# The receptance product ahead of the first value product, and the difference of neighbouring tokens on VectorE

## The chip, the cores and the metric

The kernel runs on one core of a Trainium2 chip. The metric is the device time of one execution in microseconds (us), the median of several runs. Engines are named as in the profile: PE is TensorE's matmul, PEld its weight load, DVE VectorE, ACT ScalarE, POOL GpSimd, SP SyncE.

## What is computed

Four layers work one behind the other on 4 sequences of 1024 tokens with 256 channels. The change lies in the third, of which this is the part that matters:

```python
h = rmsnorm(x, ln1_w)
sh = shift(h)                      # the token before, zero at a sequence's start
xk = h * time_mix_k + sh * (1 - time_mix_k)      # xv, xr alike
k, v = xk @ W_key, xv @ W_value
r = sigmoid(xr @ W_recept)
wkv = wkv_scan(k, v, w, u)         # out = (a + e^(u+k) v) / (b + e^(u+k)), a running sum over the tokens
x = x + r * wkv @ W_out
h = rmsnorm(x, ln2_w)
sh = shift(h)
xk = h * time_mix_k2 + sh * (1 - time_mix_k2)
xr = h * time_mix_r2 + sh * (1 - time_mix_r2)
k2 = square(relu(xk @ W_key2))     # 1024 wide
r2 = sigmoid(xr @ W_recept2)
return x + r2 * (k2 @ W_value2)
```

The first layer is a gated recurrence, the second a feed-forward net, and the fourth sends each token to 2 of 8 experts. Their gate product (x @ Wg.T), the choice of the two largest logits and the place of each token in its expert's list are worked out inside the third layer's stage.

## The kernel before

The program has three stages with a barrier between them. The middle one (about 850 to 1345 us of the span) does the third layer. The 4096 tokens are taken in 8 blocks of 512 tokens (`NBLK`, `BLK`), two blocks to a sequence. Nothing is scheduled by a tool: each engine has its own program, written out by hand, and semaphores (`c_...`, `r_...`) order them. Products are made from high and low parts: a value is rounded to a high part on ScalarE, the rest is its low part, and each product is three matmuls (high-high, low-high, high-low) per 128 input channels.

The middle stage is a pipeline over the blocks. While a block is in its second half, the first half of the next one is prepared, and the finished block ahead of it is routed. In the turn of block i TensorE does, in this order:

- `out_product(i)`: wkv times W_out (L1111, weights w_out).
- `kvr_products(i + 1, 0)`, `transpose_mid(i)`, `kvr_products(i + 1, 1)`: key, value and receptance products of the next block (L1083, input hT), with the transposes of the normalized block (L1077, h2n) between them.
- `second_half(i)`: eight key pieces of 128 channels (`keys2`, L1083, input xk), eight value products that follow them one by one (`values2`, L1152, input k_hi and k_lo, accumulated over all eight in two banks), the receptance product (`recept2`, L1111, input xr_hi and xr_lo), and, for block i - 1, the transposes, the gate product (`route_gate`, L1175) and the rank product (`route_rank`, L1182, L1184).

A key piece goes from PSUM through ScalarE (relu kf, L1291; its square rounded to the high part k_hi, L1295; its square in full, kg, L1298) to GpSimd, which subtracts for the low part k_lo (L1037). `values2(b, k)` waits for that k_lo. There are three k_hi and k_lo buffers (`KS`), so ScalarE's L1295 of piece m waits for the value product of piece m - 3, and the two banks of the key pieces make `keys2(b, m)` wait for the relu of piece m - 2.

The inputs of the second half come so: ScalarE writes h2T, the normalized block with channels on the partitions (L1282, two instructions, one for each 128 channels), with one column ahead of it for the token before. GpSimd subtracts neighbouring columns, d2 (L1021, `h2_step`; the trace calls the tile d). VectorE makes mixf = d2 * mix + h2T shifted (`mix`, L1557), first for the keys, later for the receptance. ScalarE rounds it (L1287, xk_hi and xr_hi). The low part of the keys' input is made on VectorE (xk_lo, L1561), that of the receptance on GpSimd (xr_lo, `mix_r_low`, L1026).

GpSimd's order in the turn of block i is: the residual sum of block i - 1 (L1006), `h2_step(i)`, `mix_r_low(i)`, then eight k_lo with two sums for the next block's scan among them, then the scatter of block i - 2's rows (eight indirect transfers, L1013). VectorE's order ahead of the first `mix` is: the gated product, x1 and its statistics, the statistics of block i - 1, the start of the next block's scan, `block_done(i - 1)` (L1525 and the tiny shift_x, L1527). Behind it come xk_lo, the second `mix`, the scans (L1462, L1464), quotients (L1468 to L1475) and at the end of the block `top2` of block i - 1 (L1580 to L1588, the last being chosen), which needs the gate product, `wkv_low` (rw_lo, L1479), `h_low` and `ranks_in` (taken, L1594). The next `out_product` waits for rw_lo and for taken. On ScalarE the copy xtT (L1325), which the gate product needs, stands behind the k_hi and kg of piece 6, and the sigmoid of the receptance product (L1305) behind those of piece 4.

## Time and profile before

| | us |
|---|---|
| median of 3 runs | 1847.99 |
| lowest and highest | 1844.36, 1854.27 |
| the profiled execution | 1854.08 |
| its span | 1852.3 |

The profiled execution is one of its own, 6.1 us above the median. All rows come from it. In a row of the timeline the first number is the start in us from the beginning of the span, the second is the duration, and in brackets stands how long the engine was idle ahead of it and whose instruction ended that. Matmuls are pipelined: one row's duration is longer than the distance to the next start, and the distance is what it costs in a row of them.

The turns of the blocks begin with the first matmul of the out product: at 905.79, 956.90, 1012.51, 1066.74, 1121.16, 1175.20, 1229.25 and 1283.04 us. The periods of blocks 0 to 6 are 51.1, 55.6, 54.2, 54.4, 54.0, 54.1 and 53.8 us.

### The profile page before, as it was taken

To read this page: it belongs to the slowest core of one execution; us is meant where nothing else is said; L and a number is where in the kernel's file an instruction comes from. 1 tells how busy PE (TensorE), PEld (TensorE's weight loads), DVE (VectorE), ACT (ScalarE), POOL (GpSimd) and SP (SyncE) were. 2 spreads that over 40 slices of the span, in tenths; PEclk is the share of its full clock that TensorE was granted. 3 is DMA by queue.
4 is the path that set the end of the run, shared out by engine and by line. 5 is a ranking of instruction groups with operands and counts; after the bars stand their busy time and mean duration, and the time that the engine had idled before them with its cause. 6 is when DMAs were issued, how large, how long until landed. Compare 5 with 4: busy or idle time off the path is not lost. (4 is left out here: it accounts for less than half of the span.)

```text
span 1852.3 us, 27440 instructions
## 1 busy us (share of the span) xinstructions
PE 1556.0 (84%) x8341; PEld 1241.4 (67%) x8378; DVE 1237.8 (67%) x2990; ACT 824.3 (44%) x1317; POOL 505.5 (27%) x427
## 2 busy tenths in 40 slices
PE   2498999999998989994599999997619999999960
PEld 2387877777786878873488877786515666666640
DVE  6656556575656666524789999999445666666648
ACT  4444435253534443414366866666513333333323
POOL 0011203030302121312244455556531111111123
PEclk8699999999999999997799999999858999999985
DMA  7110303020212121113000011112357111111127
GB/s 287 35 53 2 110 2 101 12 87 25 73 39 73 39 65 47 56 44 131 1 6 18 26 44 47 35 35 98 106 174 325 49 48 49 48 49 48 43 93 293
DMA packets 69317, 135.04 MB, mean 73 GB/s; under 512 B 9144, under 2 KB 46320, under 8 KB 65952
## 3 DMA queue, kind: packets, MB, share of 16 engines
q1 hardware_dynamic: 61760, 100.59, 16.0%
q0 software_dynamic: 6528, 17.97, 2.7%
q10 hardware_dynamic: 864, 14.16, 1.8%
q8 instruction: 120, 1.97, 0.5%
q14 instruction: 45, 0.37, 0.1%
HBM read 77.79 MB, written 54.89 MB: 72 GB/s over the span
## 5 line engine op out<-in xcount | busy, mean ns | idle before, releaser
L423 PE MATMUL bank<-ha_hi,h1w 128*128 128x512 f32 x512 | 200.7, 392 | 9.6 <-DVE ha_lo L711 9.6
L423 PE MATMUL bank<-hb_lo,h2w 128*128 128x512 f32 x512 | 200.4, 391 | 2.0 <-issue 2.0
L423 PE MATMUL bank<-hb_hi,h2w 128*128 128x512 f32 x512 | 200.8, 392 | 0.0
L423 PE MATMUL bank<-ha_lo,h1w 128*128 128x512 f32 x512 | 199.4, 389 | 0.0
L560 ACT ACTIVATE f<-bank,vecs 128x512 f32<-128x512 f32 x128 | 87.2, 689 | 235.9 <-PE bank L423 228.2
L1855 POOL DMA_INDIRECT expert_rows<-y,dest_i x72 | 69.0, 959 | 352.7 <-ACT y L1986 352.7
L1907 PE MATMUL bank<-experts,xT_hi 128*128 x288 | 163.2, 567 | 0.0
L423 PE MATMUL bank<-yt_hi,w 128*128 128x512 f32 x256 | 110.0, 430 | 41.9 <-issue 34.5
L354 POOL TENSOR_SCALAR o<-o,mv,r2a 128x256 f32<-128x256 f32 x32 | 40.6, 1280 | 379.4 <-ACT r2a L528 379.4
L1969 ACT ACTIVATE xT_hi<-bank 128x256 fp32r<-128x256 f32 x72 | 27.6, 384 | 215.3 <-PE bank L1881 186.4
L423 PEld LDWEIGHTS bank<-ha_hi,h1w 128*128 128x128 f32 x512 | 96.1, 188 | 32.3 <-DVE ha_lo L711 12.6
L1908 PE MATMUL bank<-experts,xT_lo 128*128 x288 | 114.5, 398 | 0.0
L1037 POOL TENSOR_TENSOR k_lo<-kg,k_hi 128x512 fp32r<-128x512 f32 x64 | 90.6, 1416 | 79.2 <-ACT kg L1298 78.6
L423 PEld LDWEIGHTS bank<-hb_lo,h2w 128*128 128x128 f32 x512 | 96.7, 189 | 22.3 <-issue 2.4
L423 PEld LDWEIGHTS bank<-hb_hi,h2w 128*128 128x128 f32 x512 | 96.7, 189 | 19.9
L423 PEld LDWEIGHTS bank<-ha_lo,h1w 128*128 128x128 f32 x512 | 96.1, 188 | 19.6
L2029 DVE CAST xT_bf<-bank 128x256 bf16<-128x256 f32 x72 | 30.6, 424 | 114.8 <-ACT xT_hi L1969 114.8
L423 PE MATMUL bank<-yt_lo,w 128*128 128x512 f32 x256 | 106.8, 417 | 0.0
L1932 PE MATMUL bank<-experts,hTe_hi 128*128 x288 | 104.9, 366 | 0.0
L1909 PE MATMUL bank<-experts,xT_bf 128*128 x252 | 99.0, 393 | 0.0
L345 POOL CAST piece_hi<-piece 128x512 fp32r<-128x512 f32 x48 | 35.4, 738 | 224.9 <-DMA piece<-in_m_dram 224.9
L544 ACT ACTIVATE act<-bank,vecs 128x512 f32<-128x512 f32 x64 | 44.0, 688 | 114.3 <-PE bank L423 114.2
(399 smaller groups left out, 4593.8 us busy)
## 6 DMA issues: line engine op xcount, KB each, us to landing
experts<-expert_weights ACTq DMA_DIRECT2D x6, 2304.0 KB, 22.2
piece<-in_m_dram SPq DMA_DIRECT2D x48, 256.0 KB, 2.9
expert_weights<-piece_hi SPq DMA_DIRECT2D x48, 256.0 KB, 2.0
rows<-routed_rows SPq DMA_DIRECT2D x72, 130.0 KB, 2.0
fy<-expert_rows SPq DMA_DIRECT2D x8, 1024.0 KB, 14.5
expert_weights<-piece_lo SPq DMA_DIRECT2D x48, 128.0 KB, 2.0
routed_rows<-fill SPq DMA_DIRECT2D x41, 130.0 KB, 2.4
experts<-expert_weights SPq DMA_DIRECT2D x2, 2304.0 KB, 12.2
```

The source lines that it names most:

```text
L345: nc.gpsimd.tensor_copy(piece_hi[:, :], piece[:, :]).then_inc(w_hi, 1)
L354: last = nc.gpsimd.tensor_scalar(o2[:, t, :], o2[:, t, :], mv2[:, t, 0:1], r2a[:, t:t + 1], SUB, MUL)
L423: last = mm(dst[:, :], a, y, start=n == 0, stop=n == 2 * n_k - 1)
L544: fn(act2[:, m % 2, :], ff[2 * (m % 2)][:, :], ACT.Silu, scale=vec("w1_s", m)).then_inc(s_silu, 1)
L560: fn(f2[:, m % 2, :], ff[m % 4][:, :], ACT.Gelu, scale=vec(scale, m)).then_inc(s_out, 1)
L1037: nc.gpsimd.tensor_tensor(k2[1][:, m % KS, :], kg[:, m % 2, :], k2[0][:, m % KS, :].bitcast(fp32), SUB).then_inc(c_k2lo, 1)
L1855: nc.gpsimd.indirect_dma_start(expert_out, bass.IndirectOffsetOnAxis(ap=dest_i[:, u:u + 1], axis=0), y4[u][:, :], None).then_inc(e_sc[u], 16)
L1907: mm(dst[:, :], hi[:, c, :], w, start=False, stop=False)
L1908: mm(dst[:, :], lo[:, c, :], w, start=False, stop=False)
L1909: last = mm(dst[:, :], bf[:, c, :], w_low, start=False, stop=c == DC - 1)
L1932: mm(dst, hi[:, c, :], w, start=False, stop=False)
L2029: cp(bf[:, :, :], src)
```

## The change

Two things are moved; no instruction is added or removed in all, and none changes its form. On TensorE the 24 matmuls of `recept2` go from behind key piece 3 to behind key piece 2, ahead of value product 0. The two subtractions of `h2_step` go from GpSimd to VectorE, between `block_done(i - 1)` and the first `mix(i)`; their waits for the transposes (`c_t2`) and for h2T (`c_h2`) go with them.

```diff
@@ pool
-            def h2_step(b):
-                pool.wait_ge(c_t2, b * DC + DC)
-                for c in range(DC):
-                    pool.wait_ge(c_h2, b * DC + c + 1)
-                    nc.gpsimd.tensor_tensor(d2[:, c, :], h2T[:, c, 1:BLK + 1], h2T[:, c, 0:BLK], SUB).then_inc(c_d2, 1)
...
             for i in range(NBLK):
                 if i >= 1:
                     residual_add(i - 1)
-                h2_step(i)
                 mix_r_low(i)
@@ pe, second_half
                 keys2(b, 2)
+                recept2(b)
                 values2(b, 0)
                 keys2(b, 3)
-                recept2(b)
                 keys2(b, 4)
@@ dve
+            def h2_step(b):
+                dve.wait_ge(c_t2, b * DC + DC)
+                for c in range(DC):
+                    dve.wait_ge(c_h2, b * DC + c + 1)
+                    tt(d2[:, c, :], h2T[:, c, 1:BLK + 1], h2T[:, c, 0:BLK], SUB).then_inc(c_d2, 1)
...
+                    h2_step(i)
                     mix(i, (0, 1))
```

On TensorE, at the end of key piece 2 of a block (matmuls of xk) and behind it, there stood the first matmuls of value product 0 (input k_hi, k_lo):

```order
L1083 MATMUL bank<-xk_hi,w_k_hi 128x512
L1083 MATMUL bank<-xk_hi,w_k_lo 128x512
L1083 MATMUL bank<-xk_lo,w_k_hi 128x512
L1152 MATMUL bank<-w_v_hi,k_hi 128x256
L1152 MATMUL bank<-w_v_lo,k_hi 128x256
L1152 MATMUL bank<-w_v_hi,k_lo 128x256
```

and now there stand those of the receptance product (input xr_hi, xr_lo), with the value product behind its 24 matmuls:

```order
L1076 MATMUL bank<-xk_hi,w_k_hi 128x512
L1076 MATMUL bank<-xk_hi,w_k_lo 128x512
L1076 MATMUL bank<-xk_lo,w_k_hi 128x512
L1104 MATMUL bank<-w_r_hi,xr_hi 128x256
L1104 MATMUL bank<-w_r_lo,xr_hi 128x256
L1104 MATMUL bank<-w_r_hi,xr_lo 128x256
```

The first matmul that waits for a k_lo has moved 24 matmuls back. The line numbers of the changed kernel are lower by 7 here, since `h2_step` left GpSimd's program ahead of it.

On VectorE, between the end of `block_done(0)` and the second `mix(1)` (d is the difference, o the output of block 0), the order was:

```order
L1525 SCALAR_TENSOR_TENSOR o_4628<-o_4628,rootC,xb_4607 128x256 x4
L1527 TENSOR_TENSOR shift_x_64<-mvC,rootC 128x4
L1557 SCALAR_TENSOR_TENSOR mixf<-d_4614,vecs,h2T 128x512 x2
L1534 BN_STATS bnC<-o_4628 128x6 x4
L1561 TENSOR_TENSOR xk_lo<-mixf,xk_hi 128x512 x2
L1557 SCALAR_TENSOR_TENSOR mixf<-d_4614,vecs,h2T 128x512 x2
```

and is now:

```order
L1518 SCALAR_TENSOR_TENSOR o_4628<-o_4628,rootC,xb_4607 128x256 x4
L1520 TENSOR_TENSOR shift_x_64<-mvC,rootC 128x4
L1547 TENSOR_TENSOR d_4614<-h2T 128x512 x2
L1556 SCALAR_TENSOR_TENSOR mixf<-d_4614,vecs,h2T 128x512 x2
L1527 BN_STATS bnC<-o_4628 128x6 x4
L1560 TENSOR_TENSOR xk_lo<-mixf,xk_hi 128x512 x2
L1556 SCALAR_TENSOR_TENSOR mixf<-d_4614,vecs,h2T 128x512 x2
```

Two subtractions stand ahead of the first pair of mixf. On GpSimd the row `L1021 ... d` between the residual sum and xr_lo is gone, and nothing else has changed there.

## Rows read from the trace of the kernel before

**Rows 1.** The page: busy time of each engine, share of the span, instructions.
```profile
PE 1556.0 (84%) x8341; PEld 1241.4 (67%) x8378; DVE 1237.8 (67%) x2990; ACT 824.3 (44%) x1317; POOL 505.5 (27%) x427
```
**Rows 2.** Waits, 850 to 1345 us: us in total, times, longest.
```profile
DVE v L1580 <- PE bank L1175: 24.3, 6, 17.7
...
PE bank L1152 <- POOL k_lo L1037: 12.3, 7, 2.2
...
DVE mixf L1557 <- POOL d L1021: 5.1, 2, 3.8
```
**Rows 3.** Timeline of TensorE, the turn of block 4.
```profile
1121.16 0.35 PE L1111 MATMUL bank<-w_out_hi,rw_hi 128*128 128x256 f32 x1 [0.28 <-DVE taken L1594]
...
1147.03 0.40 PE L1083 MATMUL bank<-xk_lo,w_k_hi 128*128 128x512 f32 x1
1149.20 0.36 PE L1152 MATMUL bank<-w_v_hi,k_hi 128*128 128x256 f32 x1 [1.77 <-POOL k_lo L1037]
...
1152.10 0.28 PE L1111 MATMUL bank<-w_r_hi,xr_hi 128*128 128x256 f32 x1
...
1154.93 0.39 PE L1083 MATMUL bank<-xk_hi,w_k_hi 128*128 128x512 f32 x1
...
1167.94 0.73 PE L1175 MATMUL bank<-wg,xtT 128*128 128x8 f32 x6
...
1175.20 0.35 PE L1111 MATMUL bank<-w_out_hi,rw_hi 128*128 128x256 f32 x1 [0.28 <-DVE taken L1594]
```
**Rows 4.** Timeline of ScalarE, second half of block 4.
```profile
1144.66 0.60 ACT L1291 ACTIVATE kf<-bank 128x512 f32<-128x512 f32 x1 [0.78 <-PE bank L1083]
...
1156.80 0.57 ACT L1291 ACTIVATE kf<-bank 128x512 f32<-128x512 f32 x1
1158.00 0.63 ACT L1295 ACTIVATE k_hi<-kf 128x512 fp32r<-128x512 f32 x1 [0.62 <-PE bank L1152]
...
1166.47 1.07 ACT L1325 ACTIVATE xtT<-bank 128x512 f32<-128x512 f32 x2
```
**Rows 5.** Timeline of GpSimd, block 1 (first row) and block 4.
```profile
978.83 4.32 POOL L1026 TENSOR_TENSOR xr_lo<-mixf,xr_hi 128x512 fp32r<-128x512 f32 x2 [6.08 <-ACT xr_hi L1287]
...
1135.40 2.29 POOL L1021 TENSOR_TENSOR d<-h2T 128x512 f32<-128x512 f32 x2 [6.18 <-ACT h2T L1282]
1143.45 3.46 POOL L1026 TENSOR_TENSOR xr_lo<-mixf,xr_hi 128x512 fp32r<-128x512 f32 x2 [5.76 <-ACT xr_hi L1287]
1146.88 2.18 POOL L1037 TENSOR_TENSOR k_lo<-kg,k_hi 128x512 fp32r<-128x512 f32 x1
```
**Rows 6.** Timeline of VectorE, block 4.
```profile
1135.68 1.02 DVE L1527 TENSOR_TENSOR shift_x<-mvC,rootC 128x4 f32<-128x4 f32 x1
1136.72 2.17 DVE L1557 SCALAR_TENSOR_TENSOR mixf<-d,vecs,h2T 128x512 f32<-128x512 f32 x2
...
1169.82 0.19 DVE L1580 TENSOR_REDUCE v<-bank 128x4 f32<-128x32 f32 x1 [1.33 <-PE bank L1175]
```
**Rows 7.** All instructions on the tile mixf: ns at least, median, at most.
```profile
L1557 DVE SCALAR_TENSOR_TENSOR mixf<-d,vecs,h2T x32: 737/740/1515, 922.6 to 1302.6; 128x512 f32<-128x512 f32 x32
...
L1561 DVE TENSOR_TENSOR xk_lo<-mixf,xk_hi x16: 668/676/692, 924.8 to 1301.3; 128x512 fp32r<-128x512 f32 x16
```
**Rows 8.** ScalarE, block 1; windows in blocks 1, 2 (clock is third from last).
```profile
993.82 0.60 ACT L1291 ACTIVATE kf<-bank 128x512 f32<-128x512 f32 x1 [1.46 <-PE bank L1083]
995.29 0.63 ACT L1295 ACTIVATE k_hi<-kf 128x512 fp32r<-128x512 f32 x1 [0.87 <-PE bank L1152]
...
985.00:989.00 4.00, 4.00 (x17) 3.61 (x18) 3.93 (x4) 3.97 (x8) 2.81 (x3) 0.57 0.00 0
...
1041.00:1045.00 4.00, 4.00 (x30) 3.72 (x29) 3.93 (x4) 3.97 (x9) 3.13 (x3) 1.00 0.02 4
```
**Rows 9.** Timeline of TensorE, block 0 and the end of block 6.
```profile
934.73 0.36 PE L1152 MATMUL bank<-w_v_hi,k_hi 128*128 128x256 f32 x1 [0.89 <-POOL k_lo L1037]
...
1281.17 0.18 PE L1182 MATMUL bank<-chosen,upper 128*128 128x8 bf16 x1 [1.25 <-DVE chosen L1588]
```

## The prediction, made before the changed kernel had run

> **What bounds the kernel now.** First the page: TensorE is busy 84% of the span and VectorE 67% [rows 1]. The change touches only the middle stage, about 850 to 1345 us, in which eight blocks of 512 tokens pass. There I read who waited for whom [rows 2]. TensorE's wait for GpSimd's low parts of the squared keys (k_lo) comes 7 times and makes 12.3 us; the VectorE wait on top2's first reduction (v), for the gate product, makes 24.3 us in 6 waits, of which one (block 7, with no next block to prepare) is 17.7, so five of about 1.33. That 1.33 us is the whole spare time of VectorE in a middle block, so VectorE is nearly a bound beside TensorE.
>
> Then one block in order of time, block 4. TensorE's rows [rows 3] run from the out product at 1121.16 to the next one at 1175.20, a period of 54.04 us. The last matmul of the third key piece starts at 1147.03, and the next instruction could stream 0.24 later, at 1147.27; the first value product starts at 1149.20, so 1.93 us are lost. What it waits for is in [rows 5]: GpSimd makes the two low parts of the receptance mix (xr_lo) from 1143.45 to 1146.91 and the k_lo of key piece 0 from 1146.88 to 1149.06. ScalarE [rows 4] is the one to look at next: from relu of piece 0 at 1144.66 its queue runs without idle to relu of piece 4 at 1156.80, waits 0.62 for value product 1 (which frees a k_hi buffer), and runs on to the copy xtT at 1166.47, which ends at 1167.54. The gate product on TensorE starts at 1167.94, top2 on VectorE follows at 1169.82, and its result, through the rank product, lets the next out product go at 1175.20.
>
> **The receptance product moved.** Its inputs were ready at 1146.91, before TensorE was free at 1147.27. It takes 2.83 us (24 matmuls; from 1152.10 to 1154.93, the next key piece [rows 3]). In its new place it covers the wait for k_lo (1149.06): it runs from 1147.27 to 1150.10, and value product 0 with key piece 3 needs 2.9 as before (1149.20 to 1152.10), less about 0.1 for the slow start behind a wait. All three end at 1152.9, where they ended at 1154.93 before: 2.0 us sooner in a block with a wait of 1.77.
>
> Does the end of the block move by 2.0? Not by the rows. Relu of piece 4 had no idle ahead of it, so it stays at 1156.80; only the 0.62 behind it goes, since value product 1 now ends before 1156. Everything behind it on ScalarE up to xtT is packed, so xtT ends at 1167.54 - 0.62 = 1166.92, and the gate product starts 0.07 later, at 1166.99 in place of 1167.94. TensorE will be waiting there: the gain is 0.95 per middle block, and about 1 us of the 2.0 turns into a new wait of the gate product for ScalarE. I take 0.95 for blocks 3, 4 and 5, whose rows are alike. Block 2 waited 0.87 in place of 0.62 for value product 1 on ScalarE, so 1.2. Block 1 has more: there relu 4 itself waited 1.46 and its k_hi 0.87 [rows 8], so ScalarE comes 2.33 sooner, and with the same 0.33 at the gate the gain is 2.66. The 1.46 is there because TensorE ran at the lower of its two levels just after the wait: the granted clock is 0.57 in 985 to 989 us, and 1.00 at the same place of block 2 behind an equally long wait [rows 8]. Since ScalarE decides here too, the gain is the same whether that dip comes again or not. Block 0 routes nothing yet and waited 0.89 [rows 9]; its end hangs on rw_lo of the next block, which leaves about 1.0 us. Block 6: TensorE waited 1.25 us for VectorE's chosen [rows 9], so VectorE decides, and I give it 0.3. Block 7 had no k_lo wait (7 waits in 8 blocks), and moving the product ahead delays key piece 3 by 2.8 us, which uses up ScalarE's idle there: 0.
> Sum: 1.0 + 2.7 + 1.2 + 3 x 0.95 + 0.3 + 0 = 8.0 us.
>
> **The subtraction moved to VectorE.** GpSimd loses two instructions per block (the pair at 1135.40 takes 2.29 us [rows 5]). VectorE gains two. Their price isn't in the trace of before; the nearest row is xk_lo, the same subtraction form of 512 elements from two SBUF tiles on VectorE, 0.676 us, two in 1.27 [rows 7]. The lower bound is that pair less what is freed; the upper bound is the same pair held up by GpSimd. What is freed: while GpSimd subtracts, VectorE's tiny shift_x takes 1.02 us at 1135.68 and its two mixf take 2.17 [rows 6], where a mixf takes 0.740 at the median and 1.515 at most [rows 7]. Undisturbed they would be 0.2 (as v, another tiny instruction, 0.19) and 1.4 (two of 0.740, overlapping a little), so 1.6 us come back against 1.27 spent: mixf starts about 0.5 later (1137.2) and ends about 0.2 sooner (1138.7 in place of 1138.89). I take a net of 0 per block, since VectorE then reaches its scans just before GpSimd's xr_lo in place of just behind it. Block 1 shows that order: its xr_lo pair takes 4.32 us in place of 3.46 [rows 5]. That would put the end of xr_lo in block 4 at 1147.8, and the moved product would wait 0.5 us. It would still end ahead of what ScalarE allows. In block 0 and block 7 mixf waited for the subtraction on GpSimd, 5.1 us in all [rows 2]. Most of that is the wait for h2T that the subtraction also has; only 1.04 less 0.68 per instruction is gained there, and since both subtractions now stand ahead of the first mixf, one of 0.68 more is added: 0. Behind the new waits for c_t2 and c_h2 on VectorE stand the first mixf and all that follows; mixf needed the same h2T before, so nothing waits that didn't.
>
> The Trainium skill (GPSIMD Engine Reference, section 8, Key points) says that GpSimd shares its SBUF interfaces with VectorE and contends with VectorE instructions that read two SBUF inputs. The stretched mixf of [rows 6] agree with it; by that rule the moved subtraction, which has two SBUF inputs too, could be held up in its turn by any GpSimd work beside it. At this place it would find none, and it is the third rival's mechanism.
>
> **The rivals.** (1) **TensorE alone sets the end**, and all of its wait is given back: 12.3 us, and 1.5 us for the dip of block 1, 13.8 in all, 1834.2. For it: TensorE is busiest, and the wait is TensorE's. Against it: ScalarE's packed queue from 1144.66 to 1156.80. It holds if the gate product wasn't held by xtT, and its price lies in the 1.05 us per middle block that I leave out.
> (2) **The wait only changes its name**: VectorE has 1.33 us to spare and the forecast uses 0.95 of it. A single VectorE instruction held for one GpSimd instruction more (1.04) in a block makes VectorE late by 0.66. In five blocks that takes 3.3 us of the gain, and a moved product that waits for a longer xr_lo takes more in block 0: a gain of 3, 1845.
> (3) **VectorE becomes the bound, and slower than before**: the two subtractions are held as mixf was (1.72 each, 0.68 + 1.04), 3.44 less the 1.6 freed, 1.8 more per block. It decides from 1.33 per block. Five blocks lose 0.5, blocks 0, 6 and 7, in which no spare time is, lose 1.8 less what the move gives, in all about +6, 1854. Against it: GpSimd is idle for 6.18 us ahead of 1135.40 and 5.76 ahead of 1143.45 [rows 5], so that nothing holds them.
>
> **How the numbers follow.** The profiled execution takes 1854.08 us with its 1852.3 us span; it would be 1846.1. The median of the three runs is 6.1 us lower, 1847.99, and the sum counts from it: 1840.0. Forecast 45%, rival 1 24%, rival 2 21%, rival 3 10%. About 0.5%, 9.2 us, is what a measurement of this kernel can tell from no change: 1838.8 and 1857.2 are the marks. The forecast is 1.2 us from the first, so 14 of its 45 go to faster: 24 + 14 = 38% faster, 6% slower (the far end of rival 3), 56% the same. The range reaches over rivals 1 and 2, 1832 to 1848, and leaves out rival 3 and a full return above rival 1's.
>
> **What would show it.** In the changed kernel the line of TensorE's wait for k_lo is gone or under 1 us in all. A wait of the gate product (L1175 before) for ScalarE's xtT of about 1 us in five or six blocks confirms the ScalarE limit; if it is missing and the period is 52.0 rather than 53.1, rival 1 is right. A short wait of the moved product for xr_lo, up to 0.5, is expected. The wait on top2's v falls from 1.33 to 0.4 or so; if it is gone and TensorE waits for chosen by over 0.2, rival 2 is. Mixf should take 1.40 per pair and the subtractions 1.27; if they take over 3, rival 3 is. The prediction is wrong in its root if the periods of blocks 3 to 5 don't lie between 52.8 and 53.6 us.

## The result and the profile after

The changed kernel took 1839.36 us, median of 16 runs (1834.67 to 1844.07), beside 1851.87 us for the kernel before in the same series (16 runs, 1844.0 to 1857.17): a ratio of 0.9941, 95% interval 0.9927 to 0.9954, some 10.9 us. A second series gave 0.9953 (0.9939 to 0.9967), 8.7 us. The forecast was 8.0 us and 1840.0, counted from 1847.99, the median of the three runs that were known then; over 16 runs the kernel before has 1851.87, 3.9 us more. So the gain was larger than forecast, and the time came out right in part because the starting point was low. The profiled execution took 1844.07 us with a span of 1842.3, 10.0 less than before.

The page's row of busy times shows hardly a difference against [rows 1]: GpSimd has 16 instructions less and 11.5 us less work, VectorE 16 more and yet 2.9 us less.

```profile
PE 1558.2 (85%) x8341; PEld 1245.8 (68%) x8378; DVE 1234.9 (67%) x3006; ACT 822.5 (45%) x1317; POOL 494.0 (27%) x411
```

The waits from 850 to 1345 us, as in [rows 2] (total, times, longest). TensorE's line for k_lo has gone from them, and so has VectorE's for d on GpSimd. The two lines that answer the forecast's questions are these:

```profile
DVE v L1579 <- PE bank L1168: 23.9, 6, 17.6
...
PE bank L1168 <- ACT xtT L1318: 4.0, 5, 0.9
```

The gate product now waits for ScalarE's copies xtT, five times, 0.8 us each. VectorE's wait on the gate product is what it was: 6.3 us in five waits beside the long one of block 7, 1.26 each (1.33 before).

TensorE's timeline in the turn of block 4, as in [rows 3]. Block 4 begins at 1118.57 us, block 5 at 1172.23.

```profile
1144.10 0.40 PE L1076 MATMUL bank<-xk_lo,w_k_hi 128*128 128x512 f32 x1
1144.45 0.39 PE L1104 MATMUL bank<-w_r_hi,xr_hi 128*128 128x256 f32 x1
...
1147.39 0.28 PE L1145 MATMUL bank<-w_v_hi,k_hi 128*128 128x256 f32 x1
...
1164.17 1.92 PE L1168 MATMUL bank<-wg,xtT 128*128 128x8 f32 x16 [0.80 <-ACT xtT L1318]
1165.95 0.36 PE L1145 MATMUL bank<-w_v_hi,k_hi 128*128 128x256 f32 x1
...
1167.94 0.41 PE L1145 MATMUL bank<-w_v_hi,k_hi 128*128 128x256 f32 x1
...
1172.23 0.28 PE L1104 MATMUL bank<-w_out_hi,rw_hi 128*128 128x256 f32 x1
```

The receptance product stands behind the third key piece with a gap of 0.1 us, and the value product behind it without one. The stop has moved 17 us down the queue, to the gate product. There is also something that wasn't forecast: behind the gate product a matmul of 256 columns takes 0.41 us where it takes 0.28 elsewhere. The windows of TensorE alone show it as granted clock (the columns are the window, its length and TensorE's busy time with its instructions, then the clock, the DMA share and GB/s):

```profile
1004.00:1008.00 4.00, 4.00 (x19) 0.50 0.01 2
...
1056.00:1061.00 5.00, 4.25 (x37) 1.00 0.02 3
1110.00:1114.00 4.00, 3.52 (x23) 0.77 0.00 0
1165.00:1171.00 6.00, 6.00 (x50) 0.72 0.14 47
1218.00:1222.00 4.00, 4.00 (x36) 1.00 0.00 0
```

Behind the gate product TensorE falls from 2.4 to 1.2 GHz in blocks 1, 3 and 4 and not in 2 and 5, though all five waited 0.7 to 0.9 us. Adding up by how much the starts of the wide matmuls lie too far apart (0.21 us instead of 0.12 for 256 columns), 2.6, 1.5 and 1.6 us go in these **half-clock stretches**. In the kernel before there was one, in block 1 behind the k_lo wait [rows 8].

ScalarE's queue in block 4, as in [rows 4]: no idle from relu of piece 0 to xtT.

```profile
1141.73 0.60 ACT L1284 ACTIVATE kf<-bank 128x512 f32<-128x512 f32 x1 [0.77 <-PE bank L1076]
...
1153.88 0.57 ACT L1284 ACTIVATE kf<-bank 128x512 f32<-128x512 f32 x1
1154.48 0.63 ACT L1288 ACTIVATE k_hi<-kf 128x512 fp32r<-128x512 f32 x1
...
1162.96 1.06 ACT L1318 ACTIVATE xtT<-bank 128x512 f32<-128x512 f32 x2
```

And the two tiles of the mix, VectorE's and GpSimd's (ns at least, median, at most), with GpSimd's pair in block 4, as in [rows 5, 7]:

```profile
L1556 DVE SCALAR_TENSOR_TENSOR mixf<-d,vecs,h2T x32: 740/744/749, 922.5 to 1296.4; 128x512 f32<-128x512 f32 x32
L1547 DVE TENSOR_TENSOR d<-h2T x16: 681/685/695, 921.3 to 1291.3; 128x512 f32<-128x512 f32 x16
```

```profile
1140.52 3.89 POOL L1020 TENSOR_TENSOR xr_lo<-mixf,xr_hi 128x512 fp32r<-128x512 f32 x2 [14.56 <-ACT xr_hi L1280]
```

Nothing holds mixf any more: at most 0.749, where 1.515 was seen before.

The readings below rest on one measure above all, the **period** of a block: from its first out product to that of the next one, from TensorE's timeline of each trace. Block 0 to block 7 is the part of the stage that all seven periods make up. A star marks a block with a half-clock stretch behind a wait of TensorE.

| kernel | 0 | 1 | 2 | 3 | 4 | 5 | 6 | 0 to 7 |
|---|---|---|---|---|---|---|---|---|
| before | 51.11 | 55.61* | 54.23 | 54.42 | 54.04 | 54.05 | 53.79 | 377.2 |
| before, second trace | 50.91 | 55.59* | 54.20 | 54.41 | 54.03 | 54.05 | 53.80 | 377.0 |
| after | 50.85 | 55.09* | 52.99 | 54.43* | 53.66* | 52.97 | 52.24 | 372.2 |
| after, second trace | 50.48 | 53.07 | 53.74* | 53.01 | 53.31 | 54.01* | 50.44 | 368.1 |
| receptance product alone | 50.57 | 53.06 | 53.60* | 53.03 | 55.48* | 52.97 | 53.64* | 372.4 |
| the same, second trace | 50.55 | 52.96 | 53.73* | 53.02 | 55.50* | 52.98 | 53.68* | 372.4 |
| subtraction alone | 50.92 | 53.56 | 53.59 | 54.44 | 54.22 | 54.10 | 52.91 | 373.7 |
| copies early (on after) | 50.27 | 53.11 | 53.09 | 53.76 | 53.38 | 53.41 | 52.28 | 369.3 |

Only stretches that cost 0.5 us or more are marked. So 5.0 us of the gain lie in these seven periods by the first two traces, and 8.9 by the second ones. Block 7 adds 0.8 and 0.3: from its start to the end of its last value product it takes 50.1 us before and 49.3 after in the first traces, 50.0 and 49.7 in the second. The other 4.2 of the 10.0 us between the first two spans can't be put down to the change. They lie before block 0 and behind block 7, and there the traces of one kernel scatter as much: from block 7's start to the end it is 569.3 us in the first trace of before and 565.4 in the second, 564.9 and 566.9 in those of after.

### The profile page after: what moved, and what is told of

It is laid out like the page before. It is cut to its first block and busy times, and to the rows that moved or that the text cites. A ratio compares the mean times of both kernels' runs of the same rounds, so it can differ in the third digit from the quotient of the medians.

```text
span 1842.3 us, 27439 instructions
## 1 busy us (share of the span) xinstructions
PE 1558.2 (85%) x8341; PEld 1245.8 (68%) x8378; DVE 1234.9 (67%) x3006; ACT 822.5 (45%) x1317; POOL 494.0 (27%) x411
## 5 line engine op out<-in xcount | busy, mean ns | idle before, releaser
L1031 POOL TENSOR_TENSOR k_lo<-kg,k_hi 128x512 fp32r<-128x512 f32 x64 | 95.3, 1489 | 63.5 <-ACT kg L1291 62.8
```

The lines of the kernel that those rows point to most:

```text
L1031: nc.gpsimd.tensor_tensor(k2[1][:, m % KS, :], kg[:, m % 2, :], k2[0][:, m % KS, :].bitcast(fp32), SUB).then_inc(c_k2lo, 1)
```

## The experiments

Twelve kernels, in three series of four; each series had the kernel before beside it (medians 1853.96, 1849.21 and 1851.48 us). "Loses" and "gains" are against the kernel before unless said otherwise.

**One part alone: the receptance product.** In the kernel before, `recept2(b)` is moved ahead of `values2(b, 0)`, and `h2_step` stays with GpSimd.

```diff
                 keys2(b, 2)
+                recept2(b)
                 values2(b, 0)
                 keys2(b, 3)
-                recept2(b)
```

> Only the receptance product is moved; the subtraction stays on GpSimd. Theory (the forecast's: ScalarE's queue up to xtT decides in the middle blocks): the k_lo wait goes as in the changed kernel, the gate product waits for xtT about 0.8 us in five blocks, and nearly all of the gain is there: 9 to 11 us of the 10.9. In the changed kernel blocks 6 and 7, where VectorE decides, are 1.5 us shorter than the forecast had them, and this I now put down to the subtraction, so 8 to 10 us here. Rival (the two edits need each other, since mixf on VectorE held by GpSimd delays xr_lo, and the moved product waits for it): TensorE waits 1 us or more per block for xr_lo, a gain under 4 us.

> The receptance product alone moved, once more: 0.41% faster than before (0.23 to 0.58) in its first run, while the whole change was 0.59% and 0.47% faster. Theory (the subtraction's move frees what it costs and adds under 1.5 us in blocks 6 and 7): 8 to 10 us under the kernel before. Rival (the subtraction brings a third of the gain): 5 to 7.5 us under it.

Measured: 0.9959 (0.9942 to 0.9977), 7.6 us, and 0.9946 (0.9928 to 0.9964), 10.0 us. The waits of TensorE, 850 to 1345 us, of the second:

```profile
PE bank L1182 <- DVE chosen L1588: 6.0, 6, 2.9
...
PE bank L1175 <- ACT xtT L1325: 4.2, 6, 1.0
...
PE bank L1111 <- POOL xr_lo L1026: 1.2, 3, 0.5
```

The k_lo wait is gone and the wait for xtT is there, with no help from the subtraction. The moved product waits for xr_lo by 0.5 at most, and never by 1 us. Most of the gain is this half's: blocks 1 to 5 are those of the changed kernel, as far as the half-clock stretches let one compare. What is missing is block 6: 53.64 and 53.68, where the whole change has 52.24 and 50.44. There TensorE waited 2.1 us for chosen in both, and a stretch of 1.6 us began behind that wait. Some of it comes back: block 7 takes 48.6 us up to its last value product in both, where it takes 49.3 and 49.7 with the whole change. (The 2.9 of the row is block 7's.) The mean of the two ratios, 0.475% against 0.53% for the whole change, leaves about 1 us for the subtraction, which these runs can't tell from nothing. Up to the last value product of block 7 the traces say the same: 6.3 and 6.0 us gained here, 5.8 and 9.2 with the whole change.

**The other part alone: the subtraction.** The changed kernel with `recept2(b)` put back behind `keys2(b, 3)`.

> Only the subtraction is moved to VectorE; the receptance product stands behind key piece 3 as before. Theory (GpSimd's k_lo of piece 0 stands behind xr_lo, and xr_lo behind mixf and ScalarE's xr_hi, so that GpSimd isn't late by its own subtraction): the k_lo wait stays at 1.5 to 1.9 us per block, the ends of the blocks hardly move, a gain of 0 to 2 us, of it most in blocks 6 and 7. Rival: k_lo comes sooner by the 0.2 to 0.5 us by which mixf ends sooner, five to seven times, a gain of 2 to 4 us. Rival of the other sign: VectorE pays 1.27 us per block and gets less back, 2 to 8 us slower.

Measured: 0.9963 (0.9946 to 0.998), 6.9 us, more than expected; the seven periods give 3.4. The k_lo wait stays:

```profile
PE bank L1145 <- POOL k_lo L1031: 11.9, 7, 2.0
```

Block 1 gains 2.05, block 2 0.64, block 6 0.88, the others between -0.2 and 0.2. In blocks 1 and 2 xr_lo had been a slow pair before (4.3 and 4.4 us); it is 3.8 and 3.9 now, k_lo comes 0.5 to 0.6 sooner, and the half-clock stretch of block 1 is not there. In blocks 3 to 5 xr_lo goes the other way, from 3.5 to 4.0 and 4.1. The first value product of block 1 before, with the matmul a microsecond on, and that of this kernel, from TensorE's timelines:

```profile
984.96 0.35 PE L1152 MATMUL bank<-w_v_hi,k_hi 128*128 128x256 f32 x1 [2.15 <-POOL k_lo L1037]
...
985.92 0.42 PE L1152 MATMUL bank<-w_v_hi,k_hi 128*128 128x256 f32 x1
```

```profile
983.24 0.36 PE L1145 MATMUL bank<-w_v_hi,k_hi 128*128 128x256 f32 x1 [1.63 <-POOL k_lo L1031]
...
984.03 0.28 PE L1145 MATMUL bank<-w_v_hi,k_hi 128*128 128x256 f32 x1
```

The two halves don't add up to the whole: 7.6 to 10.0 and 6.9 against 8.7 to 10.9. Both take the same stretch of block 1 out.

**The kernel before once more.**

> The kernel before once more, for a second trace. In the first trace block 1 takes 55.61 us with a half-clock stretch of 1.59 us lost behind its k_lo wait; with the subtraction alone moved, block 1 takes 53.56 and has none, though the k_lo wait is there. Theory (this stretch comes by chance, and is no work of the subtraction): the other blocks as in the first trace within 0.3 us, block 1 at 55.6 with a stretch or near 54 without; a ratio of 1.000 within 0.15%. Rival (the subtraction on GpSimd brings it): block 1 at 55.6 with the stretch again.

Measured: 0.9997 (0.9982 to 1.0013). All periods within 0.2 us of the first trace's, block 1 at 55.59 with the stretch. That it stands in block 1 by chance is thus less likely, though two traces of one kernel don't exclude it. That the subtraction on GpSimd brings it goes too far, though: the kernels with the receptance product alone have the subtraction there and no stretch in block 1. What the kernels that have it there behind k_lo share is a wait of 2.15 us, where it is 1.6 with the subtraction moved. But block 2 waits 2.2 us in the kernel before and has none in either of its traces, so the length of the wait alone doesn't settle it.

**More work for ScalarE.** The changed kernel with one copy more per block behind the squares of piece 2 (`kf` into a tile that nobody reads).

```diff
+                    if past_one and m == 2:
+                        fn(spare[:, :], kf[:, 0, :], ACT.Copy)
```

> The changed kernel with one more ScalarE instruction of 512 elements per block (a copy of kf into a tile that nobody reads, 0.55 to 0.6 us in a packed queue) behind key piece 2's squares. Theory (ScalarE's queue up to xtT sets the end of blocks 1 to 5): the wait for xtT grows from 0.8 to about 1.4 us and 2.5 to 3.5 us are lost against the changed kernel, 1842 to 1843 us. Rival (TensorE alone sets the end, ScalarE's wait is only at hand): at most 0.5 us lost. Rival (a longer wait also brings the half-clock stretches in more blocks): 5 us or more lost.

Measured: 0.9972 (0.9955 to 0.9989), that is 4.6 us lost against the changed kernel (from the mean of its two ratios, 0.9947), with an uncertainty of about 4. The wait:

```profile
PE bank L1169 <- ACT xtT L1319: 6.8, 5, 1.4
```

It grew by 0.56 per block, by all that was put in, and the two blocks without a stretch (2 and 5) took 53.52 and 53.50, 0.53 more than 52.99 and 52.97. **ScalarE's queue sets the end of the middle blocks, one to one**: the forecast's limit is shown, and the rival by which TensorE alone decides is out. The seven periods are 2.1 and 6.3 longer than in the two traces of the changed kernel. The longer stop didn't bring more half-clock stretches than the first trace of the changed kernel has: they stand in blocks 1, 3 and 4 again.

**ScalarE's copies early.** The changed kernel with `route_copy` ahead of key piece 6.

```diff
-                    if i + 2 < NBLK and m == 5:
-                        h_high(i + 2)
-                    if past_one and m == 6:
-                        route_copy(i - 1)
+                    if m == 5:
+                        if i + 2 < NBLK:
+                            h_high(i + 2)
+                        if past_one:
+                            route_copy(i - 1)
```

> The changed kernel with ScalarE's two xtT copies taken ahead of the relu and the squares of key piece 6 (1.06 us of copies ahead of 1.7 us of other work). Theory (the gate product waits for ScalarE's queue and for nothing else; the half-clock stretches of 1.2 to 2.4 us behind that wait come from it): the wait for xtT (0.8 us in five blocks) and the half-clock stretches behind it both vanish, the periods of blocks 1 to 5 fall from 53 to 55 us to 52.1 to 52.5, VectorE's chosen becomes the next limit; 4 to 8 us faster than the changed kernel, 1832 to 1835 us, 15 to 19 us under the kernel before. Rival (VectorE decides anyway, its wait for the gate product is only the other side of one chain): TensorE waits for chosen in place of xtT, about 0.8 us per block, within 2 us of the changed kernel. Rival (the half-clock stretches have another cause than this wait): the wait goes, but stretches of 1 us or more stay in two or three blocks.

Measured: 0.9928 (0.9907 to 0.9949). 13.3 us are gained, 3.5 more than by the change (mean ratio again 0.9947), somewhat less than the 4 to 8 expected and within the uncertainty. The waits of TensorE and of VectorE:

```profile
DVE v L1580 <- PE bank L1168: 19.1, 1, 19.1
...
PE bank L1175 <- DVE chosen L1588: 8.0, 7, 1.5
```

The wait for xtT is gone, and no half-clock stretch of over 0.5 us stands in blocks 1 to 6. But the periods are 53.1 to 53.8, no shorter than the undisturbed ones of the changed kernel (52.97 to 53.31). VectorE no longer waits for the gate product, and TensorE waits for VectorE's chosen: that rival was right. VectorE's timeline in block 4, just ahead of top2, shows where its spare 1.26 us has gone; the same instruction of the changed kernel (L1468 there) takes 0.69:

```profile
1162.36 3.35 DVE L1467 RECIPROCAL ek<-ek 128x512 f32<-128x512 f32 x1
1165.75 1.54 DVE L1469 TENSOR_TENSOR ekn<-ekn,ek 128x512 f32<-128x512 f32 x1
1167.22 0.18 DVE L1580 TENSOR_REDUCE v<-bank 128x4 f32<-128x32 f32 x1
1167.43 0.19 DVE L1581 TENSOR_TENSOR eq<-bank,v 128x32 f32<-128x32 f32 x1
1167.65 0.85 DVE L1582 SCALAR_TENSOR_TENSOR key<-eq,expert_no 128x32 f32<-128x32 f32 x1
```

With the copies first, the squares of piece 6 come 1.06 later, GpSimd's k_lo of that piece starts at 1165.47, and VectorE's ekn beside it is held 0.85 us; key meets the k_lo of piece 7 and takes 0.85, where it takes 0.53 in the changed kernel.

**The same copies early in the kernel before.**

> The kernel before with nothing changed but ScalarE's xtT copies, which are taken ahead of key piece 6's work. Theory (in the kernel before the gate product had not been held by ScalarE, whose 1 us of slack the k_lo wait gave): the k_lo wait stays at 12 us, VectorE's v wait of 1.33 shrinks or stays, the blocks' periods stay within 0.3 us of 54.05, a gain of 0 to 2 us. Rival (ScalarE already decided together with the k_lo wait, since its relu of piece 4 has no idle ahead of it): 0.5 to 1 us less per block and a gain of 3 to 6 us.

Measured: 1.000 (0.9984 to 1.0017). TensorE's k_lo wait is 12.7 us in eight, and blocks 4 to 6 take 54.06, 54.04 and 53.79, as before. Where TensorE loses its time at k_lo, ScalarE's order further down is worth nothing. Blocks 1 and 2 took 55.54 and 55.79, each with a half-clock stretch behind a k_lo wait of 2.2.

**Copies early and the subtraction left with GpSimd.**

> The receptance product moved and ScalarE's xtT copies taken ahead of key piece 6's work, the subtraction left on GpSimd. With the copies early VectorE is the engine that TensorE waits for (chosen, 8.0 us in seven waits with the subtraction on VectorE). Theory (the subtraction on VectorE costs 1.3 us and frees 1.5 to 1.7, 0.2 to 0.4 per block in favour of moving it): here 1 to 3 us slower than with the subtraction moved, 10 to 12 us under the kernel before. Rival (the move puts net work on the bound engine): 2 to 5 us faster than with the subtraction moved.

Measured: 0.9952 (0.9936 to 0.9968), 8.9 us where 10 to 12 were expected; the seven periods take 370.9, 1.6 more than with the subtraction moved (369.3). But that is no price per block. Blocks 0 to 3 and 5 take 50.28, 53.10, 52.95, 53.73 and 53.40, within 0.15 us of those with the move (50.27, 53.11, 53.09, 53.76, 53.41). The difference is in blocks 4 and 6 (54.19 and 53.24 beside 53.38 and 52.28): a half-clock stretch runs from the last microsecond of block 3 into block 4 and another stands at the end of block 6, where the kernel with the move has none. In block 6 TensorE also waits longer for chosen, 2.10 us beside 1.28. So in undisturbed blocks the move costs and pays nothing that can be seen, which is the forecast's net of 0; the rival by which it puts net work on the engine that decides is out.

**Copies early and chosen ahead of gap.**

```diff
-                tt(gap[:, :], v1[:, :], v0[:, :], SUB).then_inc(r_dv, 1)
                 tt(chosen[:, :, :], oh0[:, :, :], oh1[:, :, :], ADD).then_inc(r_m, 1)
+                tt(gap[:, :], v1[:, :], v0[:, :], SUB).then_inc(r_dv, 1)
```

> The changed kernel with the xtT copies early, and VectorE's chosen issued ahead of gap (gap alone stood between the last step of top2 and chosen, 0.08 us between the starts of the two). Theory (TensorE waits for chosen in seven blocks when the copies are early): every block ends 0.08 to 0.1 us sooner, 0.6 us in all, which no measurement can tell from the kernel without this step; 13 to 15 us under the kernel before and 2 to 4 under the changed kernel of this call. Rival (gap late makes e_gap and the positions late, which decide the next block's start on VectorE): no gain, or up to 1 us lost.

Measured: 0.995 (0.993 to 0.997), 9.2 us where 13 to 15 were expected, and 1.4 us under the changed kernel of its series (1839.59 and 1840.98); the seven periods take 369.2, where the early copies gave 369.3 without this step. The 0.6 us can't be seen. TensorE's wait for chosen did become shorter (1.3 to 1.0 in place of 1.5 to 1.1 us in blocks 1 to 6), but its wait for taken at the start of the next block grew from 0.29 to 0.36. The two kernels with early copies have a mean ratio of 0.9939 and the two series of the changed kernel 0.9947: a version surely better than the changed kernel was not found.

**The changed kernel once more.**

> The changed kernel itself once more, for its time beside the other three of this call and for a second trace. Theory (the gate product waits for ScalarE's xtT; the half-clock stretches behind that wait come and go from block to block by chance): the wait again 0.7 to 0.9 us in five blocks, half-clock stretches of 1.2 to 2.4 us at the gate product in 1 to 4 of blocks 1 to 5, in other blocks than before; 9 to 12 us faster than the kernel before. Rival (the stretches belong to fixed blocks): in blocks 1, 3 and 4 again.

Measured: 0.9953 (0.9939 to 0.9967). The wait for xtT is 4.3 us in six, the half-clock stretches stand in blocks 2 and 5, not in 1, 3 and 4. The seven periods are 4.2 us shorter than in the first trace of the same kernel, so the stretches and what they shift are worth as much as half of the change. Block 5's stretch is followed by a block 6 of only 50.44, in which TensorE waits 0.21 us for chosen where it waited 1.25 in the first trace. That VectorE and ScalarE got ahead in the slow block, so that some of the loss comes back, is the reading that fits; nothing was run for it.

**Twice and three times the subtraction's cost on VectorE.** The changed kernel with two and with four more subtractions of 512 elements per block, into a tile that nobody reads. The first of these:

```diff
                     dve.wait_ge(c_h2, b * DC + c + 1)
+                    if c == 0:
+                        tt(spare[:, :], h2T[:, 0, 1:BLK + 1], h2T[:, 0, 0:BLK], SUB)
...
                     mix(i, (0, 1))
+                    tt(spare[:, :], h2T[:, 1, 1:BLK + 1], h2T[:, 1, 0:BLK], SUB)
```

> The changed kernel with two more subtractions of 512 elements on VectorE per block, one ahead of the subtraction and one behind the first mixf pair (1.3 us of VectorE's time, as much as the change itself puts there, written into a tile that nobody reads). Theory (VectorE has 1.26 us of spare time per middle block ahead of top2, which the extra work uses up): the wait of v for the gate product falls to under 0.4 us, blocks 1 to 5 lose 0 to 0.7 us each, blocks 0, 6 and 7, where no spare time is, about 1.3 each; 4 to 7 us slower than the changed kernel. Rival (the third rival of the forecast, VectorE is the bound already): 1.3 us in all eight blocks, 10 us or more. Rival (xr_lo comes later, and the moved product waits for it, but the gate still waits for ScalarE): a wait of 1 us or more for xr_lo and under 4 us lost.

Measured: 0.9959 (0.9943 to 0.9975), 1842.71 us beside 1840.98: 1.7 us lost, uncertain by about 4, where 4 to 7 were expected. Blocks 1, 2, 3 and 5 take 53.08, 53.76, 52.98 and 52.97, to a few hundredths what they take without the extra work. The loss lies elsewhere: block 6 takes 54.75 (52.24 and 50.44 without), with a wait of 2.4 us for chosen and a stretch behind it, and block 4, with a stretch too, 55.56; the seven periods make 373.7, 1.5 and 5.6 more than in the two traces of the changed kernel. And the wait of v has not shrunk: 6.2 us in five. So in the middle blocks the time wasn't taken from it. Block 3 of both kernels shows from where. VectorE from the first scan on, first the changed kernel (its block starts at 1061.80 in the second trace):

```profile
1083.29 1.26 DVE L1455 TENSOR_TENSOR_SCAN st_b<-ew,st_b,ek 128x512 f32<-128x512 f32 x1
1084.58 2.13 DVE L1457 TENSOR_TENSOR_SCAN st_a<-ew,st_a,ekn 128x512 f32<-128x512 f32 x1
1086.63 1.71 DVE L1461 SCALAR_TENSOR_TENSOR ek<-st_b,ek 128x512 f32<-128x512 f32 x1
1088.38 1.67 DVE L1463 SCALAR_TENSOR_TENSOR ek<-e_r,ek 128x512 f32<-128x512 f32 x1
...
1094.27 1.79 DVE L1441 TENSOR_SCALAR ek<-ek 128x1024 f32<-128x1024 f32 x1
```

then the one with two subtractions more (its block starts at 1057.46):

```profile
1080.86 2.19 DVE L1456 TENSOR_TENSOR_SCAN st_b<-ew,st_b,ek 128x512 f32<-128x512 f32 x1
1083.08 2.14 DVE L1458 TENSOR_TENSOR_SCAN st_a<-ew,st_a,ekn 128x512 f32<-128x512 f32 x1
1085.14 0.66 DVE L1462 SCALAR_TENSOR_TENSOR ek<-st_b,ek 128x512 f32<-128x512 f32 x1
1085.84 0.69 DVE L1464 SCALAR_TENSOR_TENSOR ek<-e_r,ek 128x512 f32<-128x512 f32 x1
...
1091.07 0.68 DVE L1442 TENSOR_SCALAR ek<-ek 128x1024 f32<-128x1024 f32 x1
```

The scans begin 1.9 us later in the block (23.4 in place of 21.5), and the last row ends at 34.3 us of the block in both. Two instructions that took 1.7 us beside GpSimd's xr_lo and k_lo take 0.7 when they come a little later, and GpSimd's xr_lo pair, with VectorE not beside all of it, takes 2.56 in place of 4.02. In this block VectorE's lateness buys back the time in which the two engines hold each other.

The second has one more subtraction between the last two mixf and one behind them.

> The changed kernel with four more subtractions of 512 elements on VectorE per block (2.7 us): the two of the kernel with two more, one ahead of the last mixf and one behind it. With two more (1.3 us) the periods of blocks 1, 2, 3 and 5 were unchanged and the v wait too; what VectorE spent came back between 20 and 34 us of the block, where fewer of its instructions were held by GpSimd. Theory (that give is about 1.3 us and is used up, the 1.2 us of the v wait is used next): v's wait falls to 0 to 0.3 us, the moved product waits for xr_lo by about 1 us since the last mixf is 2 us later, the periods of the middle blocks rise by 0 to 0.7 us, and 4 to 8 us are lost against the changed kernel, most in blocks 0, 6 and 7. Rival (VectorE's time has gone over to its price now): 1.3 us or more per block, 10 to 14 us lost. Rival (more give than that): under 3 us lost.

Measured: 1.0011 (0.9992 to 1.0031), 12 us lost against the changed kernel (from the mean of its two ratios). Blocks 2 to 5 take 55.6 to 55.9, 2.4 to 2.9 us more than undisturbed blocks of the changed kernel, and block 1 1.8 more. The v wait stays in four cases only, there is one wait for xtT (0.4), and TensorE stops five times at the transposes of the block after next, whose banks VectorE must first have read (TensorE's timeline, block 5):

```profile
1214.77 1.58 PE L1071 MATMUL bank<-ident,y_rms 128*128 128x128 f32 x7 [2.01 <-DVE ekn L1451]
```

Behind three of these stops (blocks 2, 4 and 5) stands a half-clock stretch of 1.6 to 1.7 us, which is part of the price; block 3 has none and takes 55.7 all the same. The first 1.4 us on VectorE cost nothing in blocks 1, 2, 3 and 5; as much again cost 1.8 to 2.9. The wait for xr_lo that I expected isn't there: the last mixf, though 2 us later, held ScalarE's xr_hi up by 0.6 only.

## Why the prediction was right, and where its steps were off

The time, 1839.4 against 1840.0, lies well inside the range, and the chain that the forecast names was found. That the two agree to 0.6 us is luck, twice over. The forecast counts from a median that was 3.9 us low, and the gain was 10.9 and 8.7 us where it says 8.0. And the sum holds though its terms don't: by blocks, 5.8 us were gained up to the end of block 7 in the first traces and 9.2 in the second, with blocks 0 and 3 to 5 (and block 1 in one trace, block 2 in the other) below their terms and blocks 6 and 7 above them.

- **The k_lo wait goes, ScalarE's queue takes over at the gate product.** Right, and shown by putting work into the queue. In block 4 of [rows 4] relu of piece 4 starts 35.64 us after the block's first out product and 35.31 after the change; xtT starts at 45.31 and 44.39. Of these 0.92, 0.59 are the idle time at k_hi that the forecast took out (0.62), the rest an earlier start of the block's second half.
- **0.95 per block, a period of 53.1.** Right for an undisturbed block: 53.01 and 53.31 (3 and 4) in the second trace, 52.97 (5) in the first. Wrong as a rule for blocks 3 to 5: three of the six periods, 54.43, 53.66 and 54.01, lie above the 53.6 that the forecast itself had named as its sign of being wrong in its root, all with a half-clock stretch. The three blocks gave 1.5 and 2.2 us in place of 2.85. The root stands all the same, since the wait for xtT is there and work put into ScalarE's queue lengthens the blocks by as much. The step that failed is the sentence that ScalarE decides in block 1 "whether that dip comes again or not". It looked at the old place of the stretch only. The new wait is followed by the gate product's narrow matmuls (8 columns), and then the clock falls, in two or three of five blocks in each trace that has this wait. Block 1, forecast at 2.66, gave 0.52 with its new stretch and 2.5 without; block 2, forecast at 1.2, gave 0.5 with one and 1.2 without.
- **Block 0, 1.0.** It gave 0.3 and 0.4. The forecast named what its end hangs on (rw_lo) and then left it 1.0; the first out product of block 1 now waits 0.26 us for just that, where it hadn't waited before.
- **Block 6, 0.3.** It gave 1.55 and 3.4. With the receptance product alone it is 0.1, a stretch behind the chosen wait included, with the subtraction alone 0.9. VectorE decides there, as said; that the move of the subtraction made VectorE quicker fits the wait for chosen, 1.25 us with both moves and 2.1 with the product alone.
- **Block 7, 0.** It gave 0.8 and 0.3, and 1.4 with the receptance product alone.
- **The subtraction, a net of 0.** The prices were right: 1.29 for the pair of subtractions (forecast 1.27) and 1.41 for that of mixf (1.40). The longer xr_lo was right in direction, 3.89 in block 4 in place of 3.46, and the moved product waited for it 0.18 once, where up to 0.5 was forecast. What the term missed is that not all blocks have the slow order: in blocks 1 and 2 the move makes xr_lo shorter. Alone it is worth 2.7 us there, of which some 1.6 are the half-clock stretch of block 1 that is missing.
- **v's wait falls from 1.33 to 0.4.** Wrong: it stayed at 1.26. I took it for VectorE's whole spare time and let the shorter block use it up. The last instruction of VectorE ahead of v, in block 4 before and after:

```profile
1167.31 1.18 DVE L1475 TENSOR_TENSOR ekn<-ekn,ek 128x512 f32<-128x512 f32 x1
```

```profile
1164.33 0.69 DVE L1468 TENSOR_TENSOR ekn<-ekn,ek 128x512 f32<-128x512 f32 x1
1166.13 0.19 DVE L1579 TENSOR_REDUCE v<-bank 128x4 f32<-128x32 f32 x1 [1.10 <-PE bank L1168]
```

It ends 47.33 us behind the block's first out product before and 46.45 after: VectorE came 0.9 sooner as well. The wait is what is left after the two engines have held each other, and how long they do depends on when they meet. By the same error the second rival, and the third, which was to decide from 1.33 us of extra work per block, stood on a threshold that isn't there: 1.37 us cost nothing in blocks 1, 2, 3 and 5, 2.7 cost 2.4 to 2.9 in blocks 2 to 5.

- **The first rival**, TensorE alone, is out: the wait that it denies is there in both traces of the changed kernel, and the period of 52.0 that would have spoken for it isn't.
- **The chances.** The forecast lay 1.2 us from the mark of half a per cent; with 0.59% and 0.47% the two series fall on either side of it, where I had put 56 to "the same" and 38 to "faster". The stretches alone move a trace by more than that distance.

Of the rule that GpSimd contends with VectorE instructions that read two SBUF inputs or run in a 2-port performance mode (the Trainium skill, GPSIMD Engine Reference, section 8, Key points): the moved subtraction, which has two such inputs, found no GpSimd work beside it and took 0.685 us in all 16 cases, at most 0.695, and the two-input instructions held in the rows above (1.71 for 0.66, 1.67 for 0.69) agree with it. The tensor_scalar of one input in the last row, 1.79 in place of 0.68, is held too; in which mode it ran no row shows.

## What to carry to other kernels

When a wait is taken out, the next limit can be read from the rows of before: follow each other engine's queue, without its idle time, to the next place where the first engine needs it; here that gave the new wait to 0.2 us. Then ask what the new wait stands in front of: a short stop ahead of narrow matmuls was followed by a slower clock more often than the longer stop ahead of wide ones that it replaced. Where two engines hold each other's instructions up, as VectorE and GpSimd do here, the wait of one is no measure of its spare time; double a suspected cost to find out, since work put in the right place can be free and even shorten what comes after it. And set a small gain beside the median of many runs: the three that the forecast started from lay 3.9 us low.

## What the runs showed of the hardware

- **The clock.** In six traces the gate product waits for xtT in blocks 1 to 5, and in 14 of these 30 cases TensorE's clock fell to half (from 1.00 to 0.50 in the granted clock) within it or in the value products behind it, after waits of 0.3 to 1.4 us. The length doesn't decide: 0.26 us was followed by a stretch in block 2 of one trace, 1.40 by none in block 5 of another. In these blocks of the eight other traces, which have the same gate product without a wait, it fell in none of 40 (block 6 of one of them has the wait, 0.43 us, and a fall behind it). Behind the 29 waits for k_lo (0.35 to 2.2 us), which wide matmuls follow, it fell four times, each time behind one of the six of over 2 us. Behind the 18 waits for chosen in blocks 1 to 6 (0.8 to 2.1 us) of the three kernels with early copies and the moved product it fell twice, and in three other traces behind a wait for chosen of 2.1 to 2.4 us in block 6. Which of equal waits it is was not settled: blocks 1, 3 and 4 in two traces, 2 and 4 in three, 2 and 5 in one. That a stop and the narrow product behind it together bring it is the reading that fits. The copy added to ScalarE's queue lengthens the stop from 0.8 to 1.4 us and keeps the product, and the clock fell in three of five blocks, as in one trace of the changed kernel and in one more than in the other; a trial that keeps the stop and takes the narrow matmuls away was not made. The Trainium skill (TensorE: Matmul & The Clock Gate, A second HAM failure mode: psum-queue depth-cycling) tells of a kernel whose clock went up and down because of frequent short idle times between groups of matmuls. The rows agree as far as these stretches follow stops, and don't show why one of two equal stops is followed by one.
- **What a stretch costs.** One that begins behind the gate product or with its last matmuls and takes 1.4 to 1.6 us prolongs its block by 0.6 to 0.7, since without it the rank product would have waited for chosen or the next out product for taken (0.2 to 0.3 each in the rows of undisturbed blocks); one that begins within it and takes 2.2 to 2.6 prolongs it by 2.0 to 2.3. That top2 comes later too is the likely reason. (Block 3 with 54.43 holds 0.7 more from another cause, a wait of 0.48 us for h2n ahead of its transposes; with that wait and no stretch it takes 53.76 where the copies are early.)
- **Two engines holding each other.** An instruction of VectorE that meets GpSimd's subtraction of 512 elements takes about 1.0 us more (0.69 to 1.67, 0.66 to 1.71, 0.68 to 1.79), and a pair of GpSimd's takes 1.5 more in block 3 of the changed kernel (4.02 beside 2.56) and up to 1.9 more in all (4.39 in block 2 before, 2.52 in block 7).
- **Scatter.** The start of the middle stage's block 0 lay between 892.8 and 909.4 us in fourteen traces of kernels that are equal up to there. One profiled execution says nothing of a few microseconds. The periods of single blocks do: the two traces of the kernel before agree to 0.05 us in blocks 1 to 6 and to 0.2 in block 0, and where they differ by more in other kernels, a half-clock stretch stands in the block or in one beside it.
